# Layer 1's attention: which engine adds the second expert's rows, and which rounds the feed-forward's weights

**Profiler page.** One profiled execution on the slowest core, in us unless ns is written; L12 is line 12 of the kernel. 1 busy time (PEld: TensorE's weight loads), 2 busy tenths in 40 slices (PEclk: granted clock), 3 DMA queues, 4 the chain that ended last, 5 costly groups with the idle time before them and its releaser, 6 DMA issues.

```text
span 690.3 us, 17765 instructions
## 1 busy us (share of the span) xinstructions
PE 562.9 (82%) x5922; PEld 476.1 (69%) x5922; DVE 524.5 (76%) x1551; ACT 372.2 (54%) x694; POOL 365.2 (53%) x361
## 2 busy tenths in 40 slices
PE   6898850088998999999999999915866867989996
PEld 5666640067998999999999999904654524655664
DVE  6899884867878786666675656519996768999995
ACT  2146669514443344444444444405578659999992
POOL 1046777389999988888874333330020044554330
PEclk9999985589999999999999999967787869999998
DMA  7586899497212116877785555658953100011111
GB/s 305 181 292 188 324 406 366 107 290 178 33 34 38 28 33 82 98 95 97 99 101 56 71 64 63 103 147 260 357 181 93 31 1 2 32 38 33 39 47 61
DMA packets 103054, 87.23 MB, mean 126 GB/s; under 512 B 54963, under 2 KB 94771, under 8 KB 101942
## 3 DMA queue, kind: packets, MB, share of 16 engines
q1 hardware_dynamic: 89670, 68.27, 34.5%
q0 software_dynamic: 13296, 17.83, 16.1%
HBM read 44.35 MB, written 32.41 MB: 111 GB/s over the span
## 4 chain that ended last, share of the span: by engine, by line
PE 47%; DVE 26%; issue 6%; ACT 5%; DMA 4%; SPq 0%; DVEq 0%; ACTq 0%; POOLq 0%
PE banks L1084 26%; PE banks L1097 14%; DVE ffn_amax L1922 5%; DVE h_rounded L1951 3%; DMA z_turned<-z_rows 2%; ACT w_high L527 1%; DVE ffn_amax L1887 1%; DVE w_parts L788 1%; DVE x_rows L1718 1%; PE banks L1602 1%; PE banks L1594 1%; DVE moments_in L1722 1%; DVE x_rows L1792 1%; PE banks L1690 1%; PE banks L1117 1%
## 5 line engine op out<-in xcount | busy, mean ns | idle before, releaser
L1084 PE MATMUL banks<-z_turned,w_of_block 128*128 128x128 f16 x3408 | 203.5, 220 | 0.2 <-issue 0.2
L1084 PEld LDWEIGHTS banks<-z_turned,w_of_block 128*128 128x128 f16 x3408 | 191.6, 98 | 3.6 <-issue 0.4
L1053 POOL DMA_INDIRECT rows_of_tokens<-x_rows,row_tokens x71 | 123.4, 1738 | 73.4 <-ACT x_rows L1151 49.7
L1183 DVE SCALAR_TENSOR_TENSOR hidden_T<-banks,blk_inv,silu_T 128x512 f32<-128x512 f32 x71 | 53.3, 751 | 89.8 <-PE banks L1084 89.6
L1142 ACT ACTIVATE hidden_T_high<-hidden_T 128x512 fp32r<-128x512 f32 x71 | 44.9, 632 | 116.9 <-DVE hidden_T L1183 114.8
L1175 DVE COPY w_of_block<-w_parts 128x4096 f16 x71 | 95.7, 1349 | 4.7 <-issue 4.7
L505 POOL DMA_INDIRECT z_rows<-z_parts,places_in_regions x64 | 63.5, 993 | 60.9 <-DVE z_parts L780 41.4
L1097 PE MATMUL banks<-w_low,hidden_T_high 128*128 x284 | 85.9, 303 | 6.6 <-DVE hidden_T_low L1189 6.5
L1135 ACT ACTIVATE silu_T<-banks,blk_inv 128x512 f32<-128x512 f32 x71 | 48.8, 688 | 67.8 <-PE banks L1084 66.0
L1097 PE MATMUL banks<-w_high,hidden_T_high 128*128 x284 | 79.6, 280 | 1.2 <-DMA z_turned<-z_rows 1.2
L1097 PE MATMUL banks<-w_high,hidden_T_low 128*128 x284 | 79.3, 279 | 0.0
(11 more groups left out here) (263 smaller groups left out, 1244.9 us busy)
## 6 DMA issues: line engine op xcount, KB each, us to landing
w_parts<-in_w SPq DMA_DIRECT2D x7, 1024.0 KB, 11.8
x_rows<-in_x SPq DMA_DIRECT2D x8, 512.0 KB, 5.6
w_parts<-in_ctx_and_x_turned SPq DMA_DIRECT2D x8, 512.0 KB, 4.5
w_last_in<-in_ctx_and_x_turned SPq DMA_DIRECT2D x8, 512.0 KB, 4.4
w_low<-in_w SPq DMA_DIRECT2D x8, 512.0 KB, 8.5
rows_of_tokens<-x_rows SPq DMA_DIRECT2D x8, 512.0 KB, 7.2
rows_of_tokens<-zero_rows SPq DMA_DIRECT2D x1, 4096.0 KB, 18.0
w_last_in<-in_ctx_rows SPq DMA_DIRECT2D x32, 128.0 KB, 3.1
```

Of the source, the lines that this page charges most:

```text
L1053: pool.indirect_dma_start(token_rows[:, :], bass.IndirectOffsetOnAxis(ap=dest[:, j:j + 1], axis=0), X1[:, j % T, :], None, compute_op=ALU. ...
L1084: mm = pe.matmul(PS[:, 1 + half + 2 * u, hc * P:(hc + 1) * P], win[:, u, wp, c, at:at + P], zturn[:, j % ZB, k, :], start=(n == 0), stop=( ...
L1183: v.scalar_tensor_tensor(out=g[:, :], in0=PS[:, 2 + 2 * u, :], scalar=blk_inv[:, j:j + 1], in1=s[:, :], op0=ALU.mult, op1=ALU.mult).then_i ...
```

**Old kernel.**

- median of 3 runs: 691.61 us (690.09 to 692.29)
- the profiled execution: 692.05 us, its span 690.3 us
- busy, share of the span: TensorE / VectorE / ScalarE / GpSimd: 82% / 76% / 54% / 53%
- layer 1's attention: about 465 to 550 us of the span
- chain that ended last, by engine: PE 47%, DVE 26%, ACT 5%, DMA 4%

**Task.**

```python
x = x + _L0_ffn_ref(_layernorm(x, axis=-1), L0_ffn_w12, L0_ffn_w3, L0_ffn_gate_w)   # top 2 of 8 experts
x = x + _L1_xattn_ref(_layernorm(x, axis=-1), ctx_1024, ctx_1024, mask_BxS_bk1)
x = x + _L1_ffn_ref(_layernorm(x, axis=-1), L1_ffn_w1, L1_ffn_b1, L1_ffn_w2, L1_ffn_b2)

def _L1_xattn_ref(query, key, value, mask):       # x is 32 x 128 x 256, ctx the same
    e = jnp.einsum('bid,bjd->bij', query, key) * scale
    e = e - (1.0 - m) * NEG_BIG
    a = jax.nn.softmax(e, axis=-1)
    return jnp.einsum('bij,bjd->bid', a, value)

def weight_quant(w):                              # w1 and w2 of layer 1's feed-forward
    scale = 1.0 / jnp.clip(jnp.mean(jnp.abs(w)), EPS, None)
    return jnp.clip(jnp.round(w * scale), -1, 1) / scale
```

**Patch.** GpSimd adds tiles 8 to 31, as soon as the rows have been loaded, ahead of its centring of x for the feed-forward; VectorE keeps tiles 0 to 7 and waits for GpSimd's semaphore ahead of the moments. The loads of the rows of tile 16 and later wait for GpSimd's adds. GpSimd also rounds the two weight matrices, by the same scale and constant, after its adds and ahead of the centring; ScalarE takes their signs at steps 25 and 27 instead of 23 and 25.

```diff
-        summed = list(range(R)) + [t for s in range(T) for t in taken_at.get(s, ())]
-        sums_done = {t: i + 1 for i, t in enumerate(summed)}
+        x2_others = sem("a1_x2_by_gpsimd")
...
                 def load_rows(t):
-                    after(sp, x2_own, sums_done[t - R] if t >= R else 0)
+                    if t < 2 * R:
+                        after(sp, x2_own, t - R + 1)
+                    else:
+                        sp.wait_ge(x2_others, t - 2 * R + 1)
                     sp.dma_start(rows[:, t % RB, :], by_token[:, 1, t, :]).then_inc(r_in[t % R], 16)
...
                 # GpSimd, after its memsets
+                for t in range(R, T):
+                    pool.wait_ge(x_in[t // Q], 48)
+                    pool.wait_ge(r_in[t % R], 16 * (t // R) + 16)
+                    pool.tensor_tensor(X1[:, t, :], X1[:, t, :], rows[:, t % RB, :], ALU.add).then_inc(x2_others, 1)
+
+                for n in range(2):
+                    pool.wait_ge(scales_made, 2 * n + 2)
+                    pool.tensor_scalar(wst[:, n, :], wst[:, n, :], rec[:, n:n + 1], ROUND, ALU.mult, ALU.add).then_inc(w_round, 1)
...
                 # ScalarE
-                def round_w(n):
+                def sign_w(n):
                     act.wait_ge(magic_made, 7)
-                    act.wait_ge(scales_made, 2 * n + 2)
-                    a.activation(wst[:, n, :], wst[:, n, :], ACT.Identity, scale=rec[:, n:n + 1],
-                                 bias=magic[:, 0:1]).then_inc(w_round, 1)
-
-                def sign_w(n):
                     act.wait_ge(w_round, n + 1)
                     a.activation(wq(n), wst[:, n, :], ACT.Sign, bias=magic[:, 1:2]).then_inc(w_sign, 1)
...
-                        if (i == 2 and k >= 6) or (i == 3 and k < 2):
-                            (round_w, sign_w)[k % 2]((k + 2) // 2 % 2)
+                        if i == 3 and k in (1, 3):
+                            sign_w(k // 2)
...
                 # VectorE
                 def moments_x(t):
-                    dve.wait_ge(x2_own, sums_done[t])
+                    if t < R:
+                        dve.wait_ge(x2_own, t + 1)
+                    else:
+                        dve.wait_ge(x2_others, t - R + 1)
                     v.bn_stats(stt[:, t, :], X1[:, t, :]).then_inc(x2_stat, 1)
...
                         at_tile(masked, i, k, 1)
-                        for t in taken_at.get(s, ()):
-                            sum_own(t)
                         advance(chain, 2)
```

**Predicted.** It took VectorE to bound 479 to 513 us and ScalarE 525 to 540 us; gains of 3, 2.5 and 0.5 us made 6, less 1 for collisions with the roundings, so 5 us: 686.6 us, range 682.3 to 691.0.

**After the run.** The kernel needs nearly the same time, 0.37% more.

The changed kernel took 693.55 us (median of 26 runs, 691.18 to 696.5) against 691.32 us for the kernel before (26 runs, 689.33 to 694.02): a ratio of 1.0037, 95% interval 1.0025 to 1.005, so 2.2 us slower by the medians and 2.6 us by the ratio. The profiled execution took 695.44 us, its span 693.4 us.

What follows compares the result with a forecast made beforehand.

Steps and rivals of the forecast that it cites:

- 24 adds leave VectorE, which sets the pace from 479 to 513 us; that frees 8 us.: Layer 1's attention: moving 24 of VectorE's 32 adds, 0.425 us each, frees 10.2 us busy time, about 8 us of pace.
- Collisions cost 0.2 us for each of 24 operations, up to 5 us; with the loads' limit, 3 us are gained.: Same stretch: VectorE's adds slow from 0.42 to 0.64 us beside GpSimd, and full DMA engines limit its lead; 3 us gained.
- The roundings leave ScalarE while it is the limit: 2.5 us gained, less 1 for collisions.: 525 to 540 us: two roundings, 2.09 us each, leave ScalarE; about 2.5 of 4.2 us gained, less 1 us for collisions.
- Both roundings end before the moved signs need them.: Roundings on GpSimd, 3.9 us each, were to end before ScalarE's moved signs of the weight matrices, or nearly.
- The centring comes later, where there is slack: 0.5 us gained.: GpSimd's centring, which collided with VectorE at 506 us, moves later into slack: perhaps 0.5 us gained.
- The other side named: GpSimd's 23 us of new work delays VectorE's short chained operations, signs and centring come late: about 695 us; slower: 0.10.

**Why the prediction was wrong.**

**The main cause.** GpSimd's work blocks VectorE. While a GpSimd operation runs, an operation of VectorE whose inputs lie in on-chip memory (`tensor_tensor`, `scalar_tensor_tensor` with both inputs there, and the small `tensor_scalar`) waits until it has ended: in the changed kernel, from 473.97 to 476.75 us, four operations of 0.16 us took 0.65 to 0.73 us each, beside four GpSimd adds of 0.7 us. That costs more than VectorE's own adds. With the adds alone moved to GpSimd the kernel took 693.1 us; with GpSimd signalling at the same moments but not adding, 685.54 us; with all adds on VectorE, 691.55 us. And the kernel before with 24 adds on GpSimd into memory that nobody reads took 698.04 us, 6.5 us more. The Trainium skill, "SBUF — State Buffer", section "SBUF: two separate sides", says that VectorE and GpSimd share a pair of ports under an exclusive lock, held for a whole instruction, and that a VectorE operation with two inputs there contends for it with a GpSimd operation that reads there. By that rule the trace agrees: each blocked operation lasts as long as what was left of GpSimd's, 1.62 us beside a rounding of 1.97 us, and moments (0.41 us), reciprocals (0.15 us) and operations with one input in the matmul's banks (0.48 us) keep their lengths. A `tensor_scalar` has only one such input and was held too (1.25 us for 0.15); the same section of the Trainium skill names a second case, a mode that uses two ports, but no trace here shows in which mode it ran.

**"24 adds leave VectorE, which sets the pace from 479 to 513 us; that frees 8 us."** The first half was right: in the kernel before VectorE waited for nobody between 478.5 and 516 us. The 8 us were too many. With the adds gone altogether the kernel took 685.54 us for 691.55, 6.0 us less, and in the profiled executions the first 21 steps of the attention's pipeline took 47.5 us for 50.7. The prediction held the full DMA engines to be the next limit; the waits show VectorE waiting for the score matmuls (6.0 us, 2.5 before) and for rows only once (0.9 us).

**"Collisions cost 0.2 us for each of 24 operations, up to 5 us; with the loads' limit, 3 us are gained."** This step failed, and with it the sign. It sets 5 us lost against 8 us freed; measured by the medians it was 7.6 us lost (693.1 against 685.54) against 6.0 freed, so 1.6 us lost in place of 3 gained. The collision was seen in the trace of before but priced by an add of VectorE, which went from 0.42 to 0.64 us. What VectorE mostly runs there are chained operations of 0.16 us, and these go to 0.65: half a microsecond each, and each waits for the one before. In the first 21 steps, with the adds alone moved, such lengthened operations took 7.8 us too long together, and 2.0 us with GpSimd signalling only; these steps took 53.6 and 47.5 us. The right price stood in the trace of before, in the same centring from 506 to 511 us from which the wrong one was read:

```profile
509.35 0.57 DVE L113 TENSOR_SCALAR ffn_rst<-ffn_var 128x8 int32<-128x8 int32 x1
510.53 0.53 DVE L120 TENSOR_TENSOR ffn_tmp<-ffn_rst 128x8 f32<-128x8 f32 x1
```

**"The roundings leave ScalarE while it is the limit: 2.5 us gained, less 1 for collisions."** The mechanism was right: with the roundings off ScalarE and nothing in their place on GpSimd, steps 21 to 27 of the pipeline were 3.7 us shorter. The collision was 2.4 us, since two roundings, 1.97 us each (3.9 was predicted, scaled from a short operation as if it had no fixed cost), each held up one operation on VectorE's path. With GpSimd rounding and the signs left where they were, the kernel took 689.95 us against 691.21: 1.3 us gained, close to the 1.5 of this step.

**"Both roundings end before the moved signs need them."** They did, and the signs' new places were the loss. The sum had no term for it: a sign (ScalarE's pass over a weight matrix that keeps only the signs) takes 2.0 us, and at step 27, where none stood before, it kept TensorE waiting: steps 27 to 31 went from 7.2 to 10.3 us. TensorE was busy 2.35 of 4 us from 540 to 544 us, and its granted clock was 0.73 from 544 to 548 us, where it had been 1.00. With the rounding moved and the signs late the kernel took 692.18 us, 0.6 us more than before, which the scatter doesn't tell from nothing; against the 1.3 us gained with early signs, by the medians the late signs cost some 2 us.

**"The centring comes later, where there is slack: 0.5 us gained."** It came at 529.6 us and blocked the next chain of small operations, which had run free before: VectorE was busy 5.96 of 6 us from 530 to 536 us. What this cost in time no run shows by itself.

**The other side named** was this mechanism (GpSimd's new work holds the short chained operations up, and the signs come late), with 695 us; it deserved most of the chance that went to 686.6. The measured 693.55 us lies above the range of 682.3 to 691.0. By the medians the parts add up: the adds alone +1.6 us where 3 us were to be gained, the rounding with its late signs and centring +0.6 us where 2 us were, together +2.2.

**What to carry to other kernels.**

Work that moves from VectorE to GpSimd doesn't leave VectorE free: count, while GpSimd runs, up to a whole GpSimd operation for every small operation on on-chip memory that VectorE wants to issue, above all in chains where each waits for the one before. Let GpSimd work where VectorE reads from the matmul's banks, takes moments or idles, and price a collision by the operations that are really there, not by the mean. When work leaves an engine between the steps of a pipeline, leave what depends on it at its old step unless it isn't ready: a long operation put two steps later, in a stretch that had been free of them, cost 3 us of that stretch, and some 2 us by the medians.

**What the runs showed of the hardware that was not expected.**

- An operation on two numbers per partition took 1.25 us instead of 0.15 while GpSimd worked on a 128 x 2048 block: the length of a blocked operation is set by the other engine's, not by its own size. VectorE's small blocked operations ended 0.0 to 0.1 us after a GpSimd operation did.
- GpSimd's multiply-and-add with 128 x 256 elements took 0.48 us and with 128 x 2048 elements 1.97 us, so 0.83 ns for each further element (1.49 us for 1792) and some 0.27 us fixed; its add of two blocks of 128 x 256 took 0.70 us in a row, VectorE's 0.42.
- A short wait of TensorE late in the stage seems to be paid twice: 2.0 us for the sign itself and, behind it, a stretch at a lower granted clock (0.73 from 544 to 548 us, after 2.35 of 4 us busy at 1.00), 3.1 us together. No run parts the two.
